# Inverse square roots of four normalisations as a power of -0.5 on Pool

### What is the reference?

```python
x = x + _L0_conv_ref(_gn(x), ...)         # group norm; inside: in_proj, 3x3 conv, silu, chunked scan,
                                          #   y = (y - mu) / sqrt(var + 1e-5) * norm_w + norm_b; y * z; out_proj
t = _to_tokens(x)
t = t + _L1_attn_ref(_ln_t(t), ...)       # causal attention, 6 heads
t = t + _L1_ffn_ref(_ln_t(t), ...)        # 4 experts, top 2, gelu
x = _from_tokens(t, x)

def _ln_t(v, eps=1e-05):                  # _gn: the same over groups of 6 channels
    m = jnp.mean(v, axis=-1, keepdims=True)
    s = jnp.var(v, axis=-1, keepdims=True)
    return (v - m) / jnp.sqrt(s + eps)
```

### What was edited?

The four square roots leave ScalarE's queue and the four reciprocals VectorE's. Pool raises the variance to the power -0.5 with one `tensor_tensor` against a constant of one column, spread over 2 or 8 columns. In Pool's queue the power of the group normalisation stands behind low halves 0 to 3; those of the layer normalisations stand behind the scan's last copy of the state (two) and behind the last low halves (one).

```diff
+            p.memset(minus_half[:], -0.5).then_inc(S["half_ready"], 1)
+            pool.wait_ge(S["half_ready"], 1)
...
+            def inverse_root(k):
+                pool.wait_ge(S["ln_var"], k).then_inc(passed, 1)
+                p.tensor_tensor(ln_t[:, 1, :], ln_t[:, 0, :], minus_half[:].to_broadcast([P, CH]), ALU.pow).then_inc(S["ln_root"], 1)
             def front(it, experts):                                     # Pool
                 if experts:
                     low_halves(it, range(0, 4))
+                pool.wait_ge(reader(("gn_var",)), read(it, ("gn_var",))).then_inc(passed, 1)
+                p.tensor_tensor(gn_t[:, 5, :], gn_t[:, 3, :], minus_half[:].to_broadcast([P, 2]), ALU.pow).then_inc(S["gn_root"], 1)
...
+                inverse_root(at(it, "ln_var", 1))
+                inverse_root(at(it, "ln_var", 2))
                 pool.wait_ge(S["filled"], full(it, ("split1", 0, 0))).then_inc(passed, 1)
...
                     for h in range(AH):
                         low_halves(it, range((2 + h) * HT, (3 + h) * HT))
+                inverse_root(at(it, "ln_var", 3))
...
                 dve.wait_ge(S["gn_root"], at(it, "gn_root", 1))         # VectorE; the same in rstd
-                link(v.reciprocal(gn_t[:, 5, :], gn_t[:, 4, :]))
...
-                act.wait_ge(reader(("gn_var",)), read(it, ("gn_var",))) # ScalarE; the same for root(0), root(1), root(2)
-                s.activation(gn_t[:, 4, :], gn_t[:, 3, :], ACT.Sqrt).then_inc(S["gn_root"], 1)
```

More of the change, by code:

```diff
@@ L145 @@
 RANK = {n: i for who in ORDER for i, n in enumerate(ORDER[who])}
-DVE_STEPS = 110
+DVE_STEPS = 106
 UNITS = HALVES * EXPERTS * HT
@@ L207, in hybrid_block @@
         ln_mv = sb("ln_mv", [P, CH, 2])
+        minus_half = sb("minus_half", [P, 1])
         ln_t = sb("ln_t", [P, 4, CH])
@@ L293, in hybrid_block @@
                "gates_ready": 1, "h_filled": UNITS, "g_filled": BLOCKS, "h_hi_ready": UNITS, "h_lo_ready": UNITS, "h_used": UNITS,
-               "g_ready": BLOCKS, "y_gated": 2 * BLOCKS, "y_added": BLOCKS, "ot_copied": HALVES, "gm_in": 16, "gt_filled": 1, "gt_step": 3}
+               "g_ready": BLOCKS, "y_gated": 2 * BLOCKS, "y_added": BLOCKS, "ot_copied": HALVES, "gm_in": 16, "gt_filled": 1, "gt_step": 3, "half_ready": 1}
         FIRST = {"drained_act": PER["drained_act"], "drained_dve": PER["drained_dve"], "out_sent": 64,
@@ L522, in rstd @@
                     dve.wait_ge(S["ln_root"], at(it, "ln_root", k + 1))
-                    link(v.reciprocal(ln_t[:, 1, :], ln_t[:, 3, :]))
                     link(v.scalar_tensor_tensor(ln_t[:, 2, :], mean, -1.0, ln_t[:, 1, :], ALU.mult, ALU.mult))
@@ L899, in out_of @@
                     s.activation(dst, src, func, **kw).then_inc(S["drained_act"], 1)
-                def root(k):
-                    act.wait_ge(S["ln_var"], at(it, "ln_var", k + 1))
-                    s.activation(ln_t[:, 3, :], ln_t[:, 0, :], ACT.Sqrt).then_inc(S["ln_root"], 1)
                 def split_high(name, dst):
@@ L970, in front @@
                     out_of(("yt", c), y_tok[:, c, :], bank(("yt", c))[:, 0:D_INNER])
-                root(0)
                 for n in range(HALVES):
@@ L977, in front @@
                     out_of(("x1", c), x1[:, c, :], bank(("x1", c))[:, 0:C_MODEL])
-                root(1)
                 split_high("split1", qkv_in)
@@ L1022, in front @@
                 start_sum(0)
-                root(2)
                 start_sum(1)
```

### Where does the old version spend its time?

The page is one execution under the profiler, slowest core; times in us unless marked ns, Lnnn a source line. Parts: engine busy times, 40 slices in busy tenths (PEclk is TensorE's granted clock), DMA queues, the critical chain, the costliest instruction groups (busy, mean ns, idle before and its releaser), DMA issues.

```text
span 7304.3 us, 107767 instructions
## 1 busy us (share of the span) xinstructions
PE 6346.2 (87%) x34224; PEld 4380.5 (60%) x34224; DVE 4033.2 (55%) x8392; ACT 3342.9 (46%) x5542; POOL 1516.5 (21%) x1572
## 2 busy tenths in 40 slices
PE   4778989889898898988989898898988989889898
PEld 3455656656566565666656566565665656666566
DVE  6555465554745546465464655546555465554642
ACT  2334535445353444635435454353544535444364
POOL 1012122121222112221212211212212122221223
PEclk8778889798897988979889898888979889798898
DMA  1000000000000000000000000000000000000000
GB/s 51 5 8 5 12 7 3 11 8 11 5 3 11 7 11 5 5 8 7 11 5 11 7 3 11 5 11 7 3 10 8 11 5 3 11 7 11 5 5 6
DMA packets 24094, 62.01 MB, mean 8 GB/s; under 512 B 5074, under 2 KB 5908, under 8 KB 23444
## 3 DMA queue, kind: packets, MB, share of 16 engines
q1 hardware_dynamic: 23444, 53.99, 2.5%
HBM read 41.39 MB, written 12.58 MB: 7 GB/s over the span
## 4 chain that ended last, share of the span: by engine, by line
PE 69%; DVE 18%; issue 6%; ACT 6%; DMA 0%; POOL 0%; DVEq 0%; SPq 0%; ACTq 0%; POOLq 0%
PE h_ps L1047 11%; PE front_ps L1047 9%; DVE xs L618 8%; PE front_ps L1098 6%; PE front_ps L1271 6%; PE front_ps L1193 5%; PE front_ps L1255 5%; PE h_ps L1242 3%; PE front_ps L1284 3%; PE front_ps L1174 2%; PE front_ps L1211 2%; PE front_ps L1177 2%; DVE mx L713 2%; PE y_ps L1076 2%; PE y_ps L1073 1%
## 5 line engine op out<-in xcount | busy, mean ns | idle before, releaser
L806 POOL TENSOR_TENSOR h_lo<-h_raw,h_hi 128x512 fp32r<-128x512 f32 x768 | 1064.4, 1394 | 3978.4 <-ACT h_hi L889 3975.8
L1047 PE MATMUL h_ps<-ffn_in,w 128*128 128x512 f32 x3840 | 1085.9, 422 | 85.0 <-DVE mx L713 48.3
L1047 PEld LDWEIGHTS h_ps<-ffn_in,w 128*128 128x128 f32 x3840 | 762.4, 203 | 299.9 <-DVE mx L713 71.3
L888 ACT ACTIVATE h_raw<-h_ps,b 128x512 f32<-128x512 f32 x768 | 529.1, 689 | 677.5 <-PE y_ps L1077 485.8
L713 DVE TENSOR_REDUCE mx<-h_ps 128x1 f32<-128x512 f32 (+3 forms) x1152 | 589.8, 553 | 354.4 <-PE h_ps L1242 284.9
L618 DVE SCALAR_TENSOR_TENSOR xs<-x_pad,conv_w,xs 128x1024 f32<-128x1024 f32 x512 | 736.2, 1438 | 18.3
L899 ACT ACTIVATE probs<-front_ps 128x512 f32<-128x512 f32 (+3 forms) x1152 | 505.5, 489 | 508.4 <-PE front_ps L1258 359.7
L481 DVE SCALAR_TENSOR_TENSOR y_ps<-y_ps,b,gate_rows 128x512 f32<-128x512 f32 x256 | 181.4, 754 | 664.1 <-PE y_ps L1077 664.1
L889 ACT ACTIVATE h_hi<-h_ps,b 128x512 fp32r<-128x512 f32 x768 | 526.1, 685 | 0.0
L899 ACT ACTIVATE att<-front_ps 128x512 f32<-128x512 f32 x384 | 229.4, 597 | 632.2 <-PE front_ps L1193 632.2
L1271 PE MATMUL front_ps<-probs,v_tok 128*32 128x512 f32 (+3 forms) x2304 | 494.7, 507 | 0.0
(11 more groups left out here) (221 smaller groups left out, 12126.0 us busy)
## 6 DMA issues: line engine op xcount, KB each, us to landing
x_raw<-x_dram SPq DMA_DIRECT2D x16, 512.0 KB, 3.9
x_raw<-x_dram SPq DMA_DIRECT2D x32, 256.0 KB, 4.8
x_res<-x_dram SPq DMA_DIRECT2D x16, 512.0 KB, 3.8
out_dram<-acc SPq DMA_DIRECT2D x32, 256.0 KB, 2.0
x<-group_mean_dram SPq DMA_DIRECT2D x16, 256.0 KB, 2.8
x_res<-x_dram SPq DMA_DIRECT2D x16, 256.0 KB, 4.5
out_dram<-acc SPq DMA_DIRECT2D x32, 128.0 KB, 2.3
w_raw<-w_dram SPq DMA_DIRECT2D x4, 768.0 KB, 4.9
```

The lines of the kernel that those rows point to most:

```text
L806: p.tensor_tensor(h_lo[:, u % 2, :], h_raw[:, u % 2, :], h_hi[:, u % 2, :].bitcast(F32), ALU.subtract).then_inc(S["h_lo_ready"], 1)
L888: s.activation(h_raw[:, u % 2, :], up_ps(u), ACT.Gelu, bias=b1[:, col:col + 1])
L1047: last = mm(dst, l, r, start=start and i == 0, stop=stop and i == 4)
```

### How long did it take before?

| what | before |
|---|---|
| time, median of 3 | 7308.36 us |
| profiled execution, its own time | 7306.24 us |
| its span | 7304.3 us, granted clock 0.874 |
| PE busy | 6346.2 us (87%) |
| DVE busy | 4033.2 us (55%) |
| ACT busy | 3342.9 us (46%) |
| POOL busy | 1516.5 us (21%) |
| chain that ended last | PE 69%, DVE 18%, issue 6%, ACT 6% |
| roots of the layer normalisations (ACT, x48) | 208 ns each |
| reciprocals behind them (DVE, x48) | 203 ns each |
| root of the group normalisation (ACT, x16) | 203 ns each |

### What was expected?

The chain around the group normalisation, from variance through image and first projection to the convolution, was taken to set each looped image's pace. 7308 us plus 54 (40 group normalisation, 14 layer normalisations) gave 7362 us, range 7328 to 7408.

### Faster or slower?

Run time went up by 1.7%.

The changed kernel takes 7437.18 us (median of 4 runs, 7427.43 to 7441.16) against 7309.07 us: a ratio of 1.0174, 95% interval 1.0157 to 1.0192, 128 us slower, where 54 had been forecast.

What follows compares the result with a forecast made beforehand.

Steps and rivals of the forecast that it cites:

- The layer normalisations: Variance to scale-and-subtract, Pool idle: 1.0 us with the power against 0.69 with root and reciprocal; 0.3 times 48, 14 us lost.
- the estimate of 0.6 us for the power: Pool's power on 2 columns, estimated from its low half of 1.31 us for 512 columns; range 0.2 to 1.3 us.
- The late group normalisation: Power behind Pool's fourth low half, which needs gelu 3: first projection 2.7 us later in 15 images, 40 us.
- TensorE's clock: A slow TensorE after the longer wait for the image: named only for the range's high end, 7408 us, without a price.
- The table loads: Load ahead of gelu 3 on ScalarE goes, 1.28 us of the path in each looped image; the other loads were hidden.

### Why the prediction missed

The change made the kernel 128 us slower (7437.18 against 7309.07 us); 54 had been forecast, with a range that ended at 7408 us. The direction was right. Two things made it slower. The largest single term, and the main cause of the miss, is the time that the power takes on Pool in the layer normalisations, where nothing hides it: 60.7 us. About as much comes from the group normalisation's power, which stood behind other work in Pool's queue: 38.1 us of later projections and 27.6 us of slower ones. In the prediction's sum the first of these three terms was four times too small, the second held and the third was left out.

**The layer normalisations: right in kind, wrong in size, and the main cause of the miss.** The step that failed was the estimate of 0.6 us for the power, made from the price of a subtraction on Pool (1.31 us for 512 columns) and from a width of 2 columns, although three of the four powers have 8. A power on Pool took 697 ns for 2 columns and 1633 ns for 8; even the high end of the range had only 1.3 us. With nothing to hide it, variance to scale went from 0.68 us (0.91 in the third normalisation) to 2.02: 60.7 us over 48 of them, where 14 had been forecast. Two runs show it. With the layer normalisations put back on root and reciprocal the changed kernel took 7355.79 us, 81 less. With a multiplication on Pool in place of the power, on the same 8 columns, which leaves the root out, the instruction took 0.20 us, variance to scale 0.59, and the kernel 7354.63, 83 less. So Pool and its handoffs (0.19 us in, 0.03 out) are not the cost. Both runs gain more than those stretches hold, by some 20 and 14 us. In the traces both are 8.9 us shorter than the changed kernel between the third layer normalisation and the group variance of the next image, and 4 to 5 us shorter between projection and convolution; why was not isolated.

**The late group normalisation: held.** The prediction said that the power, put behind Pool's fourth low half (the subtraction that follows ScalarE's gelu 3), would start the projection 2.7 us later in each of the 15 looped images, 40 us in all, although gelu 3 itself loses its table load. Measured from the group variance to the projection, in the median image: 11.6 us before, 14.3 after, and 38.1 us in all. Here the steps fit too: in the last image the low half ended 7.20 us after the variance row began (7.19 by the prediction), and from there to the normalisation of the image it took 0.88 us (0.9). With the power moved ahead of that low half and nothing else changed the kernel took 7347.17 us, 90 less: 60 on this wait, 28 on the projection behind it.

**TensorE's clock: left out of the sum.** A slow TensorE after the longer wait stood only in the high end of the range, at no price. In the wait TensorE idled 3.2 to 3.9 us in each looped image. In the last one the ten products of the first projection then ran at a granted 0.52 in place of 1.00, that is at 1.2 GHz for nearly all of the time in place of 2.4, and took 4.57 us in place of 2.58, and the convolution waited for them: 27.6 us over all images. With 14 products whose result nothing uses put into that wait the kernel took 7409.89 us, 27 less, though the image came no earlier. In the trace 20.0 of the 27.6 us came back: in ten of the 15 images the granted clock was 1.00, and in five it still fell, which is open. The Trainium skill ("TensorE: Matmul & The Clock Gate", Part 1) says that the throttled state is the default and that activity releases it; the traces agree, with 0.52 after the idle stretch and 1.00 in ten of 15 images after the filled one.

**The table loads: nearly held.** The prediction counted 1.28 us a looped image for the load ahead of gelu 3 and took the others to be hidden. The roots went with 80 table loads of 1283 ns, 103 us of ScalarE. The load ahead of gelu 3 stood on a path, and it shows once the power is early: variance to projection is then 21.5 us below the kernel before, about 1.2 us in the median image. At the layer normalisations before, the first one's load ended ahead of the variance and the second needed none, but the third one's ended 0.25 us behind it:

```profile
7150.62 1.28 ACT L903 ACT_TABLE_LOAD   x1
...
7151.48 0.17 DVE L521 TENSOR_SCALAR ln_t<-ln_mv 128x8 f32<-128x8 f32 x1
7151.91 0.21 ACT L903 ACTIVATE ln_t<-ln_t 128x8 f32<-128x8 f32 x1
```

That is why the third took 0.91 us from variance to scale and the others 0.68: 3.6 us in all that the prediction took to be hidden. The Trainium skill ("ScalarE: Activation LUTs", "What ACT_TABLE_LOAD costs") puts a switch at 1283 ns for the load and about 1380 for a drain; here the load agrees, but gelu began 0.02 us after it, and once the load was gone gelu began 1.28 us sooner behind the TensorE product that it waits for.

The terms measured, 60.7, 38.1 and 27.6, and 5.0 us elsewhere, make the 131.4 us by which the span grew (7435.7 against 7304.3).

### What carries over to other kernels?

An operation without a row in the profile has no price: take the widest of its uses, give it bounds, and let the range reach the high one, above all where the path waits for it alone 48 times. An instruction moved to another engine starts when that engine's queue lets it, so ask what stands ahead of it there; here one place earlier was worth 90 us. No run had the group normalisation's power early and the layer normalisations on root and reciprocal; an estimate from the 21.5 us that the early power saves in its wait is some 20 us below the kernel before. When TensorE waits longer, price the work behind the wait at its lower clock as well.

### What was not expected of the hardware?

A power on Pool took 697 ns for 2 columns of 128 partitions and 1633 ns for 8, eight times the 0.20 us of a multiplication on the same 8 columns. By these two widths it is an estimate of 157 ns a column.

A small VectorE operation can stretch sevenfold beside Pool. In the timeline of the changed kernel, last image:

```profile
6855.25 1.27 POOL L807 TENSOR_TENSOR h_lo<-h_raw,h_hi 128x512 fp32r<-128x512 f32 x1 [2.95 <-ACT h_hi L900]
6855.43 1.11 DVE L565 TENSOR_TENSOR gn_t<-gn_t,gn_mv 128x2 f32<-128x2 f32 x1
```

This addition on 2 columns took 0.16 us in 13 of the 16 images, and here it ends at 6856.54, just behind Pool's subtraction (6856.52). In the changed kernel either this addition or the multiplication ahead of it took 0.74 to 1.24 us in ten images. The Trainium skill ("SBUF — State Buffer", "SBUF: two separate sides") says that a VectorE operation with two inputs in SBUF and a Pool operation that reads SBUF take a port pair in turn, for the whole instruction; the trace agrees. It cost little: from the statistics of the image to the variance took 1.8 us more in all. In the two runs without the power in the layer normalisations none of these operations took over 0.29 us.
